# Grouping a step's two score products ahead of its other TensorE work

### What does this kernel compute?

```python
q = rms_norm(jnp.dot(x, q_kernel)); k = rms_norm(jnp.dot(x, k_kernel)); v = jnp.dot(x, v_kernel)
...                                      # 16 query heads, 4 key and value heads, rotary embedding
logits = jnp.einsum('btkgh,bskh->bkgts', q * scale, k)
probs = jax.nn.softmax(logits.astype(jnp.float32), axis=-1).astype(logits.dtype)
encoded = jnp.einsum('bkgts,bskh->btkgh', probs, v)
x = _layernorm(x + jnp.dot(encoded.reshape(B, T, N * H), out_kernel))
gate_value = jax.nn.gelu(_qdot(x, w_gating[0]))          # _qdot: both operands rounded to fp8
outputs = _qdot(gate_value * _qdot(x, w_gating[1]), w_linear)
x = _layernorm(x + outputs)
...                                      # second layer: gated recurrence and feed-forward
```

### What was edited?

In each step the second score product and the values' product move up, directly behind the first score product. What stood between the two score products now comes after the values' product and ahead of what already stood there. The order on the other engines is not touched.

```diff
                 for sc in range(NCH):
                     if sc < NCH - 1:
                         scores(u, 2 * sc + 2)
+                        scores(u, 2 * sc + 3)
                     elif u < UNITS - 1:
                         scores(u + 1, 0)
+                        scores(u + 1, 1)
+                    encoded(u, sc)
 
                     if b and (k, sc) == (1, 1):
                         if b == 1:
                             pe.wait_ge(w_raw_used, 6)
                         up0(b - 1, 0)
                     if b and (k, sc) == (1, 2):
                         up0(b - 1, 1)
                     if (k, sc) == (2, 1):
                         turn_enc(u - 1)
                     if b >= 2 and (k, sc) == (2, 2):
                         down0(b - 2, 1)
                     if b and (k, sc) == (2, 3):
                         up0(b - 1, 4)
                     if b and (k, sc) == (3, 0):
                         up0(b - 1, 5)
                     if (k, sc) == (3, 2):
                         turn_enc(u - 1)
-
-                    if sc < NCH - 1:
-                        scores(u, 2 * sc + 3)
-                    elif u < UNITS - 1:
-                        scores(u + 1, 1)
-                    encoded(u, sc)
```

### Where does the old version spend its time?

How to read it: one execution, slowest core, us unless ns; L and a number is a source line. 1 busy time by engine, 2 the same in 40 slices (tenths; PEclk the granted TensorE clock), 3 DMA queues, 4 the chain that set the end, 5 groups by cost and what they waited for, 6 DMA issues and landing times.

```text
span 1198.5 us, 23803 instructions
## 1 busy us (share of the span) xinstructions
PE 1098.4 (92%) x8776; PEld 698.0 (58%) x8776; DVE 859.8 (72%) x1712; ACT 618.2 (52%) x1859; POOL 90.1 (8%) x64
## 2 busy tenths in 40 slices
PE   5757989887779999989999999999999999999998
PEld 2522233334447676856667776767776766666665
DVE  3776467776758888568888658888658888566446
ACT  3776887874445555235555335555335555433332
POOL 1100000000121101011010101010101010100001
PEclk9889999998889999989999999999999999999999
DMA  2411000110200000000000000000002000000000
GB/s 70 199 36 67 1 31 25 56 63 0 89 1 1 0 0 1 1 19 1 0 0 17 3 1 1 1 0 12 7 1 77 0 0 36 1 19 1 35 35 36
DMA packets 7839, 28.21 MB, mean 24 GB/s; under 512 B 1632, under 2 KB 2656, under 8 KB 6880
## 3 DMA queue, kind: packets, MB, share of 16 engines
q1 hardware_dynamic: 7776, 27.35, 6.3%
HBM read 21.05 MB, written 2.10 MB: 19 GB/s over the span
## 4 chain that ended last, share of the span: by engine, by line
PE 71%; DVE 13%; issue 9%; ACT 5%; DMA 1%; POOL 0%; POOLq 0%; DVEq 0%; ACTq 0%
PE ps L1503 13%; PE ps L1488 10%; PE ps L1666 7%; PE ps L1799 6%; PE ps L1617 5%; PE ps L1810 3%; PE ps L1600 3%; PE ps L1516 2%; PE ps L1528 2%; PE ps L1575 2%; DVE region_b_sb L1025 2%; PE ps L1340 2%; PE ps L1611 2%; PE ps L1590 2%; PE ps L1551 1%
## 5 line engine op out<-in xcount | busy, mean ns | idle before, releaser
L1503 PE MATMUL ps<-region_a_sb 128*128 (+1 forms) x768 | 187.8, 383 | 5.5 <-ACT region_b_sb L523 5.5
L1488 PE MATMUL ps<-region_a_sb 128*128 128x512 f16 x576 | 133.5, 384 | 12.6 <-ACT region_b_sb L514 7.3
L458 ACT ACTIVATE region_b_sb<-ps 128x1024 f32<-128x1024 f32 x128 | 123.3, 1026 | 26.4 <-PE ps L1330 26.3
L529 ACT ACTIVATE region_b_sb<-ps 128x256 f32<-128x256 f32 x128 | 51.8, 405 | 132.7 <-PE ps L1503 132.7
L1503 PEld LDWEIGHTS ps<-region_a_sb 128*128 128x128 f16 x768 | 72.9, 99 | 76.9 <-issue 7.3
L981 DVE RECIPROCAL region_b_sb<-region_b_sb 128x512 f32<-128x512 f32 x32 | 107.3, 3353 | 1.1
L1488 PEld LDWEIGHTS ps<-region_a_sb 128*128 (+1 forms) x576 | 56.3, 99 | 74.9 <-issue 16.5
L386 POOL TENSOR_TENSOR region_b_sb<-region_b_sb,half_sb 128x8 f32<-128x8 f32 x32 | 52.4, 1636 | 581.5 <-DVE region_b_sb L986 581.5
L554 ACT ACTIVATE region_a_sb<-ps 128x128 f32<-128x128 f32 x256 | 66.9, 284 | 41.9 <-PE ps L1617 41.9
L565 ACT ACTIVATE region_b_sb<-ps,region_b_sb 128x64 f32<-128x64 f32 x256 | 77.8, 335 | 15.7 <-DVE region_b_sb L1063 14.5
L1666 PE MATMUL ps<-w_out_sb,region_b_sb 128*128 128x256 f16 x768 | 85.8, 273 | 0.0
(11 more groups left out here) (182 smaller groups left out, 2035.9 us busy)
## 6 DMA issues: line engine op xcount, KB each, us to landing
w_out_sb<-in_w_all SPq DMA_DIRECT2D x16, 448.0 KB, 4.1
xs_sb<-x_sb SPq DMA_DIRECT2D x8, 512.0 KB, 3.4
region_b_sb<-in_w_ff SPq DMA_DIRECT2D x3, 1024.0 KB, 4.7
region_b_sb<-in_x_t SPq DMA_DIRECT2D x4, 512.0 KB, 3.5
x_sb<-in_x SPq DMA_DIRECT2D x1, 2048.0 KB, 7.8
region_b_sb<-in_w_out SPq DMA_DIRECT2D x1, 2048.0 KB, 9.1
region_a_sb<-in_w_ug SPq DMA_DIRECT2D x1, 2048.0 KB, 8.3
out_x<-x_sb SPq DMA_DIRECT2D x3, 512.0 KB, 2.6
```

The source lines that it names most:

```text
L458: nc.scalar.activation(probs[:, s % 4], ps[:, 2 * (s % 2):2 * (s % 2) + 2, :], ACT.Exp).then_inc(exp_done, 1)
L1488: last = nc.tensor.matmul(ps[:, bank, :], columns_of(w, k, p, n * 128, 128), xp[:, k, :], start=(i == 0), stop=(i == len(products) - 1))
L1503: last = nc.tensor.matmul(ps[:, c % 2, :], xp[:, k, c * TOK:(c + 1) * TOK], columns_of(w, k, p, QKS, VG), start=(i == 0), stop=(i == len(p ...
```

### How long did it take before?

| | before |
|---|---|
| median of 3 runs | 1201.27 us (1199.53 to 1201.85) |
| the profiled execution | 1200.36 us, span 1198.5 us |
| TensorE busy over the span | 1098.4 us (92%) |
| VectorE, ScalarE busy over the span | 859.8 us (72%), 618.2 us (52%) |
| 170 to 216 us (batch 2): TensorE, VectorE, ScalarE busy | 41.52, 36.56, 36.82 of 46.00 us |
| ScalarE idle ahead of the 128 exponentials | 26.4 us |
| one score pair alone, two adjacent (timeline) | 0.39 us, 0.60 us |

### Faster or slower?

The kernel now needs 0.91% more time.

| | before | after |
|---|---|---|
| median | 1201.56 us (1199.53 to 1203.33, 4 runs) | 1212.26 us (1212.15 to 1213.23, 4 runs) |
| ratio | | 1.0091, 95% interval 1.0074 to 1.0109 |
| the profiled execution's span | 1198.5 us | 1210.5 us |

A forecast was written before the change was run, and what follows sets the result against it. TensorE and VectorE both work near their limit, so no single engine sets the pace. 1.9 + 1.2 + 1.0 = 4.1 us in each of batches 2 and 3, 8 together, less 1: 1201.3 + 7 = 1208.3 us, range 1203.0 to 1212.0.

The forecast's parts named there:

- the first up product of a batch: In batches 2 and 3, it moves behind the second score pair and the values' product, so starts 1.9 us later.
- the second half of the down product: In batches 2 and 3, it moves behind a score pair and a values' product; VectorE's residual comes 1.2 us later.
- the second transposition of a unit: In batches 2 and 3, it moves behind the values' product; the normalisation ahead of the weight split comes about 1 us later.
- Batch 1 and batch 0 should come out within 0.5 us of even: Batch 1, where VectorE has little to do, and batch 0 were to change by no more than 0.5 us.
- I take off 1 us for slack on the way: Over the whole kernel, slack was to take back 1 us of the 8 us lost in batches 2 and 3.
- TensorE alone sets the pace: Rival: VectorE's slack absorbs later pieces; some 20 moved pieces each save up to 0.18 us, 1197.7 us; faster 0.08.

### Why the forecast had the cause right and the size too small

**The main cause.** Three kinds of feed-forward and transposition work on TensorE feed VectorE, and the change issues them later: the first up product of a batch, the second half of the down product and the second transposition of a unit. VectorE works through a long list in fixed order, was already waiting for the first two, and reaches the third without slack. With only these three put back to their old place the changed kernel took 1202.5 us beside 1201.52 us; with only these three moved, the old kernel took 1215.76 us beside 1202.32, 13.4 us more. So these three carry the measured 10.7 us (1201.56 to 1212.26).

**What was predicted per batch held.** The forecast was 1.9 us for the first up product, 1.2 for the down product and 1.0 for the transposition, 4.1 us in each of batches 2 and 3. The trace of batch 2 shows VectorE's lag behind the kernel before growing by 1.92, 0.99 and 0.99 at these places, together 3.9 us, and batch 3 the same once the 1.06 us that the clock gives back there (below) is allowed for. The down product's own move cost the 1.2 us forecast: moved alone it lost 1.21, and in the change its second half fell 1.20 us further behind than its first. The lag grew by 0.99 only, because the step before, with its score products now adjacent, won 0.21; where that pair stayed split (only the three kinds moved), the first half kept the 5.95 us of lag of the first rounding (5.94) and nothing was won. The forecast left out one late hand-over, the first transposition of a unit, and rightly: VectorE waits 0.90 us for it, but it then waits for the down product in any case.

**Two steps failed.** Both are terms of the sum. "Batch 1 and batch 0 should come out within 0.5 us of even" was wrong: the trace shows 1.05 us lost in batch 0 and 0.62 in batch 1. In batch 0 the later transposition holds back a normalisation and a weight split of 2.0 us, and the next copy of a unit with them. "I take off 1 us for slack on the way" was wrong too: in batches 2 and 3 the lag of each late hand-over is kept through the batch's end. Only in batch 1 is some taken back: its first rounding comes 1.91 us later, of which 0.62 is left. So the sum of the moved pieces is 1.05 + 0.62 + 3.9 + 3.9 = 9.5 us in place of 7, which with the median before gives 1211 us, inside the stated 1203.0 to 1212.0; the measured 1212.26 lies just above it.

**The rest is TensorE's clock, and is partly open.** The sum had no term for it. In the profiled execution the output projection of batch 2 took 6.05 us at a granted clock of 0.52 where it took 3.72 at 1.00 before; in the stretch before it, TensorE had waited 2.08 us for VectorE's copy of the last unit in place of 0.87. Net of what the exponentials take back, this adds 1.7 us and brings the lag at the end of batch 3 to 11.12 us. The fall does not need the change: in the kernel before, the projections of the four batches took 3.72, 5.41, 3.72 and 5.75 us in one execution, and with only the down product moved, which acts from batch 2 on, batch 0's took 6.32. The Trainium skill, page "TensorE: Matmul & The Clock Gate", section "Part 1: The HAM clock gate", says that the clock gate watches activity in step with itself and not with the kernel, so that the point at which one kernel changes level at its start differs from run to run. The 3.72 and 6.32 us at one place show such a difference in mid-kernel.

Yet with the second transposition late the lower level is the more frequent. In the three kernels that have it behind the values' product (the change, this move alone, all three moves), 17 of 18 runs had a mean granted clock of 0.969 or less over the whole execution, and in their traces the projections of batches 2 and 3 all took 5.1 us or more; in the other kernels, the one before included, it was 33 of 74 runs. Of 26 runs of the kernel before, the 10 at 0.967 to 0.969 had a median of 1202.70 us and the 16 at 0.971 to 0.974 one of 1199.97. All four runs of the change lie at 0.967 to 0.969, and against those 10 it is 9.6 us slower, close to the 9.5 of the moves. So by this estimate about 1 us of the 10.7 is the clock's. Why the level falls in one run and not in another stays open.

**The strongest objection was that TensorE alone sets the pace**, so that adjacent score products save up to 0.18 us each. They do save something, but little beside the late hand-overs: 0.21 us ahead of the down product in batch 2, and about 0.8 us in batch 1, where the change keeps 0.62 us of lag and the three critical moves alone keep 1.45. In the times no saving shows: with the other 13 pieces moved and the three put back, the kernel took 1202.5 us beside 1201.52.

**The tempting wrong reading of the page after** is that ScalarE starves: its wait ahead of exponentials grew by 9.4 us, almost the loss. With the adjacent score products kept and only the values' product put behind the moved pieces, that wait was 33.3 us, against 26.4 before and 35.8 in the change, and the kernel took 1202.73 us beside 1201.52. With only the down product moved it was 32.5 us, at 1203.26 us beside 1202.32, and with only the second transposition moved 28.9 us, at 1205.41 beside 1201.52: the time does not follow the wait.

### What carries over to other kernels?

When two engines hand work back and forth, an instruction order is judged by when each hand-over is issued, and not by how tightly the producer is packed: look at the consumer's rows for a wait that the moved piece ends, and count its delay in full until a row shows where slack takes it back. A wait that grows by about the loss need not be its cause; keep the wait, remove the suspected cause, and see whether the time follows. Where a sum is made for the costly stages, make it for the stages called even as well, since small terms of one sign add up.

### What did the runs show of the hardware?

The same output projection of 16 matmuls of 128x256 took 3.72 us at a granted clock of 1.00 and between 5.1 and 6.5 us in others (6.05 us at 0.52), and which it was changed from batch to batch within one execution and between executions at a place that no edit had reached (3.72 against 6.32 us in batch 0). Of 1.7 us lost or won there, about 1.06 us was returned by the exponentials of the next batch, the first of which begins before the projection ends: in the kernel with only the first up product moved, the lag fell by 1.7 us at batch 1's projection (3.72 us against 5.41 before) and rose by 2.97 instead of 1.92 at the next up product. Such swings are as large as the effect of moving one kind of piece: single runs of the kernel with only the down product moved spread from 1198.70 to 1207.18 us. The lag of rows inside a batch told apart what these times could not.
